# Attention two heads at a time: scores and maxima on row halves of the array, values and denominators on column halves

### What does this kernel compute?

```python
h = _layernorm(x) * (1 + ca) + sa
# _L0_attn_ref(h):
h = norm_scale * x / (rms(x) + EPS) * split_scale
q = (h @ Wq.T).reshape(b, s, H, dh)
k, v = (h @ Wk.T), (h @ Wv.T)            # (b, s, G, dh)
scores = jnp.einsum('bghsd,bgtd->bghst', q, k) / np.sqrt(dh)
attn = jax.nn.softmax(scores, axis=-1)
out = jnp.einsum('bghst,bgtd->bghsd', attn, v)
return x + out @ Wo.T
# then
x = x + ga * attn_out
h = _layernorm(x) * (1 + cb) + sb
x = x + gb * ffn(h)     # argmax router over 8 experts, silu(g) * u, down
```

### Which lines change?

Heads are taken in pairs, one of each group, so that eight rounds replace 16 steps per batch. The rows of Wq and the columns of Wo are loaded in an order that puts the two heads of a round on partitions 0 to 63 and 64 to 127. The scores of a round are four products for each head (high by high, low by high, high by low, ones by the maximum) on 64 rows, and the maxima one product for each head on 64 rows; the two heads write two banks. One exponential and one reduction serve both. Values and a block of ones are multiplied by the probabilities on 64 columns for each head, which gives outputs and denominators with queries along the bank; VectorE takes the reciprocal of the denominators and multiplies, with nothing turned. Scores have one buffer of two banks instead of two of one bank. Two buffers instead of one hold the input rows x. The lists of steps are new.

```diff
-    STEPS = HEADS * TPB
-    MK = DH + TPB
+    ROUNDS = HPG * TPB
+    half_of = lambda g: slice(g * DH, (g + 1) * DH)
...
-            ps = [att.enter_context(nc.psum_tensor(f"bank{i}", [P, 512], f32)) for i in range(8)]
-            ST, O, X = ps[0:2], ps[2:4], ps[4:8]
+            banks = lambda name, n: att.enter_context(nc.psum_tensor(name, [P, n, 512], f32))
+            st, od, turned, mx = (banks(name, 2) for name in ("st", "od", "turned", "mx"))
+            ST, O = [[two[:, i, :] for i in range(2)] for two in (st, od)]
+            X = [turned[:, 0, :], turned[:, 1, :], mx[:, 0, :], mx[:, 1, :]]
...
-            qa = pair("qa", [P, HEADS, S], f32r)
-            qb = pair("qb", [P, HEADS, S], f32r)
-            ka = pair("ka", [P, GROUPS, S], f32r)
-            kb = pair("kb", [P, GROUPS, S], f32r)
-            va = pair("va", [P, TPB, GROUPS, DH + 1], f32)
-            k_hi = sa_("k_hi", [P, S], f32r)
-            prob = sa_("prob", [P, 2, S], f32)
-            inv = sa_("inv", [P, TPB], f32)
-            o_cols = sa_("o_cols", [DH + 1, S], f32)
-            o_row = sa_("o_row", [P, TPB, P], f32)
-            o_t = sa_("o_t", [P, HEADS // 2, S], f32)
+            q_hi = pair("q_hi", [P, HPG, S], f32r)
+            q_lo = pair("q_lo", [P, HPG, S], f32r)
+            q_max = pair("q_max", [P, HPG, S], f32r)
+            k_hi = pair("k_hi", [P, S], f32r)
+            k_lo = pair("k_lo", [P, S], f32r)
+            va = pair("va", [P, TPB, GROUPS, DH], f32)
+            prob = sa_("prob", [P, 2, GROUPS, S], f32)
+            od_raw = sa_("od_raw", [P, 2, S], f32)
+            inv = sa_("inv", [P, S], f32)
+            o_t = sa_("o_t", [P, HPG, S], f32)
+            ones_v = sa_("ones_v", [P, DH], f32)
+            ones_r = sa_("ones_r", [P, P], f32r)
...
+            PREP_STEPS = ["t0", "t1", "q0", "k", "q1", "v"]
+            MAX_STEPS = names("m", TPB) + ["mt0"] + [f"m{TPB + t}" for t in range(TPB)] + ["mt1"]
+            prologue = ["t0", "t1", "q0", "k", "m0", "q1", "m1", "v", "m2", "m3", "mt0"]
+            MAX = [[[(0, "m4")], [(0, "m5")], [(0, "m6")], [], [], [(1, "m0")], [(1, "m2")], [(1, "m4")]]]
+            PREP = [[[], [], [(0, "m7"), (0, "mt1")], [], [(1, "t0"), (1, "t1"), (1, "q0"), (1, "k")],
+                     [(1, "q1"), (1, "m1")], [(1, "m3"), (1, "v"), (1, "mt0")], []]]
+            for b_ in range(1, B):
+                n_ = b_ + 1
+                more = n_ < B
+                MAX.append([[(b_, "m5")], [(b_, "m6")], [(b_, "m7")]]
+                           + ([[(n_, "m0")], [(n_, "m1")], [(n_, "m2")], [(n_, "m3")], [(n_, "m4")]] if more else [[]] * 5))
+                PREP.append([[(n_, "t0"), (n_, "t1")], [(n_, "q0"), (n_, "k")], [(b_, "mt1")], [(n_, "q1")], [],
+                             [(n_, "v")], [(n_, "mt0")], []] if more else [[], [], [(b_, "mt1")]] + [[]] * 5)
...
+            WO_AT = 2
+            CLOSE_T = [None] + [6] * (B - 2) + [5]
...
+                wo_heads = io["L0_attn_Wo"].rearrange("(o p) (g i c) -> o i p g c", p=P, g=GROUPS, i=HPG)
+                for o in range(KD):
+                    for i in range(HPG):
+                        sp.dma_start(wo_raw[:, o, i * P:(i + 1) * P].rearrange("p (g c) -> p g c", g=GROUPS),
+                                     wo_heads[o, i]).then_inc(raw_loaded, 16)
...
+                wq_heads = io["L0_attn_Wq"].rearrange("(g i c) d -> g c i d", g=GROUPS, i=HPG)
+                for g in range(GROUPS):
+                    act.dma_start(wq_raw[half_of(g), :, :], wq_heads[g]).then_inc(raw_loaded, 16)
...
-                def prep_q(p, g):
-                    wait(act, prep_pe, f"q{g}", p)
-                    if g == 0:
-                        w(act, scored, STEPS * (p - 1))
-                    for i in range(HPG):
-                        for r in (0, DH):
-                            A(qa[p % 2][r:r + DH, HPG * g + i, :], X[0][i * DH:(i + 1) * DH, :], ACT.Copy).then_inc(prep_act.sem, 1)
+                def prep_q(p, r):
+                    wait(act, prep_pe, f"q{r}", p)
+                    A(q_hi[p % 2][:, r, :], X[0], ACT.Copy).then_inc(prep_act.sem, 1)
                 def prep_k(p):
                     wait(act, prep_pe, "k", p)
-                    for g in range(GROUPS):
-                        for dst in (ka, kb):
-                            A(dst[p % 2][0:DH, g, :], X[1][g * DH:(g + 1) * DH, :], ACT.Copy).then_inc(prep_act.sem, 1)
-                    wait(act, prep_dve, "k1", p - 1)
-                    A(k_hi[DH:P, :], X[1][DH:P, :], ACT.Copy).then_inc(prep_act.sem, 1)
+                    A(k_hi[p % 2][:, :], X[1], ACT.Copy).then_inc(prep_act.sem, 1)
                 def prep_v(p):
                     wait(act, prep_pe, "v", p)
-                    w(act, pved, STEPS * (p - 1))
-                    A(va[p % 2][:, :, :, 0:DH], X[1][:, :].rearrange("p (t g c) -> p t g c", t=TPB, g=GROUPS),
-                      ACT.Copy).then_inc(prep_act.sem, 1)
-                def copy_o(n, hh):
-                    act.wait_ge(pved, STEPS * n + (hh + 1) * TPB)
-                    w(act, o_by_row, HEADS * n + hh)
-                    A(o_cols[:, :], O[hh % 2][0:DH + 1, :], ACT.Copy).then_inc(o_copied, 1)
-                def evacuate_o(n, j):
-                    act.wait_ge(o_turned, 2 * n + j + 1)
-                    wait(act, close_pe, "wo1", n - 1)
-                    A(o_t[:, j, :], O[1][:, :], ACT.Copy).then_inc(o_live, 1)
+                    A(va[p % 2][:, :, :, :].rearrange("p t g c -> p (t g c)"), X[1], ACT.Copy).then_inc(prep_act.sem, 1)
+                def copy_od(n, r):
+                    act.wait_ge(pved, 4 * (HPG * n + r + 1))
+                    w(act, normed, HPG * n + r)
+                    A(od_raw[:, :, :].rearrange("p o s -> p (o s)"), od[:, :, :].rearrange("p o s -> p (o s)"), ACT.Copy).then_inc(od_copied, 1)
...
+                both = lambda two: two.rearrange("p g s -> p (g s)")
                 for b in range(B):
-                    for s in range(STEPS):
-                        act.wait_ge(scored, STEPS * b + s + 1)
-                        w(act, pved, STEPS * b + s - 1)
-                        A(prob[:, s % 2, :], ST[s % 2][:, :], ACT.Exp, scale=SCALE).then_inc(exped, 1)
+                    for s in range(ROUNDS):
+                        act.wait_ge(scored, GROUPS * (ROUNDS * b + s + 1))
+                        A(both(prob[:, s % 2, :, :]), both(st[:, :, :]), ACT.Exp, scale=SCALE).then_inc(exped, 1)
...
+                    if step.startswith("mt"):
+                        wait(dve, max_pe, step, p)
+                        V.tensor_tensor(q_max[p % 2][:, i, :].rearrange("r (t c) -> r t c", t=TPB),
+                                        X[2][:, i * P:(i + 1) * P].unsqueeze(1).to_broadcast([P, TPB, P]), mask[:, :, :],
+                                        ALU.mult).then_inc(max_dve.sem, 1)
+                    elif step[0] == "m":
+                        wait(dve, max_pe, step, p)
+                        V.tensor_reduce(neg_max[:, i // TPB, :].rearrange("p (g c) -> p g c", g=GROUPS)[:, :, i % TPB], mx[:, :, :],
+                                        AX.X, ALU.max, negate=True).then_inc(max_dve.sem, 1)
...
-                def norm(b, hh):
-                    acc = O[hh % 2][:, 0:TPB * (DH + 1)].rearrange("p (t c) -> p t c", t=TPB)
-                    dve.wait_ge(o_by_row, HEADS * b + hh + 1)
-                    w(dve, normed, HEADS * b + hh)
-                    V.reciprocal(inv[:, :], acc[:, :, DH]).then_inc(inverted, 1)
-                    dve.wait_ge(inverted, HEADS * b + hh + 1)
-                    w(dve, o_turned, 2 * b + hh // 2)
-                    V.tensor_tensor(o_row[:, :, (hh % 2) * DH:(hh % 2 + 1) * DH], acc[:, :, 0:DH],
-                                    inv[:, :].unsqueeze(2).to_broadcast([P, TPB, DH]), ALU.mult).then_inc(normed, 1)
+                        wait(dve, prep_act, "k", p)
+                        V.tensor_tensor(k_lo[p % 2][:, :], X[1], k_hi[p % 2][:, :].bitcast(f32), ALU.subtract).then_inc(prep_dve.sem, 1)
+                def norm(n, r):
+                    dve.wait_ge(od_copied, HPG * n + r + 1)
+                    w(dve, normed, HPG * n + r)
+                    V.reciprocal(inv[:, :], od_raw[:, 1, :]).then_inc(inverted, 1)
+                    dve.wait_ge(inverted, HPG * n + r + 1)
+                    wait(dve, close_pe, "wo1", n - 1)
+                    V.tensor_tensor(o_t[:, r, :], od_raw[:, 0, :], inv[:, :], ALU.mult).then_inc(normed, 1)
+                def norm_last():
+                    n, r = B - 1, HPG - 1
+                    dve.wait_ge(pved, 4 * (HPG * n + r + 1))
+                    w(dve, normed, HPG * n + r)
+                    for j in range(2):
+                        c_ = slice(j * S // 2, (j + 1) * S // 2)
+                        V.reciprocal(inv[:, c_], O[1][:, c_]).then_inc(inverted, 1)
+                    for j in range(2):
+                        c_ = slice(j * S // 2, (j + 1) * S // 2)
```

(193 more changed lines are left out.)

146 lines of the change are left out of this document (51 added, 95 removed).

### What does the profiler show before the change?

One profiled execution on the slowest core, in us unless ns is written; L12 is line 12 of the kernel. 1 busy time (PEld: TensorE's weight loads), 2 busy tenths in 40 slices (PEclk: granted clock), 3 DMA queues, 4 the chain that ended last, 5 costly groups with the idle time before them and its releaser, 6 DMA issues. The chain is left out here.

```text
span 400.0 us, 5318 instructions
## 1 busy us (share of the span) xinstructions
PE 324.3 (81%) x1429; PEld 221.7 (55%) x1430; DVE 230.6 (58%) x483; ACT 199.4 (50%) x364; POOL 169.9 (42%) x142
## 2 busy tenths in 40 slices
PE   4368886799997999989999835009999999999991
PEld 1246333454655447554564625008888888888870
DVE  4646553577383745637342443435777788788850
ACT  2635544854746755464336321055666666666630
POOL 5104145042524550504135240335577777777641
PEclk9857599999998999999999985558999999999998
DMA  7434527960391127203103531013233333333220
GB/s 229 165 97 155 193 98 253 365 229 0 57 369 34 53 90 215 49 6 94 52 0 54 146 53 52 0 24 93 71 95 93 94 101 93 104 101 98 90 69 0
DMA packets 32873, 42.33 MB, mean 106 GB/s; under 512 B 6953, under 2 KB 24493, under 8 KB 32852
## 3 DMA queue, kind: packets, MB, share of 16 engines
q1 hardware_dynamic: 26676, 30.13, 24.6%
q0 software_dynamic: 4560, 11.16, 9.3%
q10 hardware_dynamic: 1616, 0.80, 0.7%
HBM read 33.19 MB, written 11.90 MB: 113 GB/s over the span
## 5 line engine op out<-in xcount | busy, mean ns | idle before, releaser
L1083 PE MATMUL bank<-prob,va 128*65 128x512 f32 x128 | 69.1, 623 | 5.4 <-ACT prob L638 5.3
L739 DVE TENSOR_REDUCE neg_max<-bank 128x1 f32<-128x512 f32 x64 | 41.6, 686 | 25.0 <-PE bank L981 24.4
L1070 PE MATMUL bank<-qa,ka 128*128 128x512 f32 x64 | 52.2, 815 | 2.5 <-DVE qb L733 2.5
L638 ACT ACTIVATE prob<-bank 128x512 f32<-128x512 f32 x64 | 37.9, 594 | 28.7 <-PE bank L1071 28.5
L1288 PE MATMUL fbank<-w_down,a_t 128*128 x184 | 43.5, 379 | 0.8 <-ACT a_t L1322 0.8
L1232 POOL DMA_INDIRECT out_dram<-yb,idx x23 | 31.8, 1380 | 26.0 <-DVE yb L1389 20.1
L1366 DVE TENSOR_TENSOR wg_lo<-w_gate,wg_hi 128x1024 fp32r<-128x1024 f32 x23 | 28.2, 1225 | 23.9 <-issue 14.5
L1217 POOL DMA_INDIRECT hg<-h_d,idx x23 | 30.8, 1340 | 19.2 <-DMA idx<-slots_d 9.7
L1288 PEld LDWEIGHTS fbank<-w_down,a_t 128*128 128x128 f32 x184 | 34.8, 189 | 6.4 <-issue 1.0
L1317 ACT ACTIVATE sg<-fbank 128x512 f32<-128x512 f32 x23 | 13.8, 598 | 41.0 <-PE fbank L1263 41.0
L471 POOL DMA_INDIRECT slots_d<-token,slot x16 | 15.9, 996 | 42.6 <-DVE slot L819 39.0
(11 more groups left out here) (191 smaller groups left out, 713.4 us busy)
## 6 DMA issues: line engine op xcount, KB each, us to landing
w_gate<-L_ffn_gate_w_dram SPq DMA_DIRECT2D x8, 512.0 KB, 8.0
w_up<-L_ffn_up_w_dram SPq DMA_DIRECT2D x8, 512.0 KB, 8.9
w_down<-L_ffn_down_w_dram SPq DMA_DIRECT2D x8, 512.0 KB, 8.1
xh_d<-w_down SPq DMA_DIRECT2D x4, 512.0 KB, 7.0
x<-xh_d SPq DMA_DIRECT2D x4, 512.0 KB, 6.0
res_d<-mod_d SPq DMA_DIRECT2D x1, 2048.0 KB
res_d<-x SPq DMA_DIRECT2D x4, 512.0 KB, 6.3
h_d<-crow SPq DMA_DIRECT2D x4, 512.0 KB, 3.3
```

What stands on the lines that cost most here:

```text
L638: A(prob[:, s % 2, :], ST[s % 2][:, :], ACT.Exp, scale=SCALE).then_inc(exped, 1)
L739: V.tensor_reduce(neg_max[:, i:i + 1], X[2 + i % 2][:, :], AX.X, ALU.max, negate=True).then_inc(prep_dve.sem, 1)
L1070: T.matmul(ST[s % 2][:, :], ka[b % 2][:, hh // HPG, c], qa[b % 2][:, hh, :], start=True, stop=False)
L1083: T.matmul(O[hh % 2][0:DH + 1, :], va[b % 2][:, t, hh // HPG, :], prob[:, s % 2, :], start=(t == 0), stop=(t == TPB - 1)).then_inc(pved, 1)
```

### What were the times without the change?

| | before |
|---|---|
| median of 3 runs | 402.78 us |
| profiled execution | 401.71 us, span 400.0 us |
| TensorE busy | 324.3 us (81%) |
| VectorE busy | 230.6 us (58%) |
| ScalarE busy | 199.4 us (50%) |
| GpSimd busy | 169.9 us (42%) |
| chain that ended last | TensorE 30% of the span |

### What did the forecast say?

The prediction took TensorE to bound the attention stage (busy 52.89 of 55 us). From 402.8 us it took 23 us removed and 8 us added, 387.8 us in sum; it forecast 388 us, 8 times in 10 between 369 and 409.

### Did it help?

New time over old: 1.0238, so slower.

The changed kernel takes 411.72 us (median of 4 runs, 411.42 to 412.4) against 403.03 us: 1.0238 of the time before, 95% interval 1.0209 to 1.0267. It is slower by some 8.7 us where 388 us was forecast. Some executions of a kernel fall in a state that is some per cent slower; times and ratios here leave them out (403.9 us with copies for the reciprocals, where one recorded expectation has 405.6 us, with them in).

A forecast was written before the change was run, and what follows sets the result against it.

The forecast's parts named there:

- VectorE and ScalarE have slack, so the reciprocals and the changes of shape together cost about 8 us, a guess.: Attention: array-mode changes three times a round plus VectorE's 512-element reciprocals add 8 us; VectorE and ScalarE busy 22.74 and 27.26 of 55 us.
- Halves work at the same time, so scores and weighing keep their price.: Attention on TensorE: concurrent halves need the same array passes, so weighing stays near 69.1 us and score products near 75.9 us.
- Half of the maxima gives 8 us.: Attention's maxima products: 64 passes become 32, saving about 8 us net of overlap, from 23.1 us for 58.
- The transposes give 11 us.: Attention on TensorE: all transposes of outputs and normalised rows, 6.7 and 4.9 us, disappear, saving 11 us.
- Fewer copies before the first score give 4 us.: Before the first score: five or six small ScalarE copies of Q and K disappear, saving about 4 us.
- The rival, row halves one after the other at 425 us,: Attention on TensorE: serial row halves add 128 score passes, +30 us, and maxima save nothing; about 425 us; no separate chance given.

### Why was the prediction wrong?

The main cause is VectorE's queue, whose instructions start in the order in which they were put there. With reciprocals of 512 elements and waits for GpSimd ahead of the reductions that TensorE needs next, TensorE stands for up to 3 us at a time, and its products behind such a wait often run at half the clock. With copies in place of the reciprocals (so without the division) and the waits moved behind the reductions the kernel took 398.6 us instead of 411.7, 1.1% less than before the change. The time from the first score to the last weighing fell by 16.3 us, of which 5 are waits of TensorE and 11 its busy time, for the same products at a clock of 0.95 of full speed instead of 0.90; some 5 us were lost again behind the attention.

- *VectorE and ScalarE have slack, so the reciprocals and the changes of shape together cost about 8 us, a guess.* This is the step that failed. VectorE was busy 22.7 of 55 us before, and after the change 104 of 195 us in the whole attention; its load was never the limit. Its order was. Each reduction of maxima now uses both banks, so the next maxima can't start until it is done, and whatever stands ahead of it in the queue is added to TensorE's path: 3.34 us for a reciprocal, 5.7 us of waiting for GpSimd's power. TensorE's waits between the first score and the last weighing rose from 15.8 to 26.4 us (length less busy time); by what ended them, those for VectorE rose from 7.2 to 19.0 us, those for ScalarE fell from 8.8 to 3.5, so the single buffer of scores that ScalarE empties isn't what cost. With copies and the new order the waits for VectorE were 12.9 us.
- *The clock was in no term.* It fell from 0.97 to 0.90 of full speed over the attention, with several stretches at 1.2 instead of 2.4 GHz; 0.03 of 183.7 us and 0.10 of 194.8 us are at most 5.5 and 19.5 us lost, 14 us more, part of it while TensorE stood anyway. Four of the stretches come right behind a wait of 2.5 to 3.1 us, three for VectorE and one for GpSimd. With only the order of VectorE's queue changed, a wait of 2.55 us went, and the Wo products behind it took 3.69 us instead of 6.73. But a wait doesn't settle it: with full-array products for the weighing the same Wo products took 3.69 us behind a wait of 2.49 us. And one stretch at half clock, from about 200 us, has only a wait of 0.86 us ahead of it, behind small router products. So how much of the lost clock is due to the waits stays open.
- *Halves work at the same time, so scores and weighing keep their price.* The first half was right: pairs of row halves start every 0.24 us, pairs of column halves every 0.91 us, about as one full product does (0.23 and 0.96 us). The second was not: a round without maxima takes 3.01 us, the two steps it replaces 2.64, and 32 times 0.37 us is 12 us. With full-array products for weighing alone it stayed at 3.04 us, with full-array products everywhere it was 2.65: what costs is row halves beside another shape, and most of it is seen at the changes between them. The Trainium skill, "TensorEngine Tiling (Array Packing)", section "Tiling Modes", says that changing the tiling mode, not the tile, drains the engine; the trace agrees, at about 0.36 us for a round with two changes. The trace of before had the price: a lone 64-row product between other shapes started 0.32 us after the one ahead of it and held the next one back by 0.43 us, where two in a row start about 0.24 us apart.
- *Half of the maxima gives 8 us.* The maxima pair stands beside the scores in the same shape and adds 0.22 us to a round (3.23 us with it). But counted by the distances between starts in the attention, scores, weighing and maxima together came to 116 us before (58 of the 64 maxima in it) and 117 us after (56 of its 64), at the lower clock: what the halved maxima save goes into the changes of shape and the clock.
- *The transposes give 11 us.* They gave about 7.3: busy times of overlapping matmuls were added, where the distances between starts are 4.0 and 3.3 us.
- *Fewer copies before the first score give 4 us.* 2.7 us: the first score came at 40.0 instead of 42.7 us.
- *The rival, row halves one after the other at 425 us,* did not happen. The kernel became slower in another way, which the forecast had put into its guess of 8 us.

Counted by starts, the 11.1 us that the attention lost are 10.7 us more of waits, 3.2 us more for the Wo products, 3.2 us for projections, router and other small products and 1.3 us for scores, weighing and maxima, less 7.3 us of transposes.

How the 13 us divide between reciprocals and order is only roughly known: 403.9 us with copies alone and 406.1 us with the new order alone, with intervals of 0.5% to either side. The full weight of the changes of shape in the time isn't settled either: with copies, new order and full-array products in place of all halves the kernel took 396.0 us, 2.6 us less than with halves, with twice the maxima to compute.

### What carries over to other kernels?

An engine's busy share says nothing of what its queue holds up: for every long or waiting instruction that a change puts into an in-order queue, find the next instruction behind it that the bounding engine waits for, and add the delay there. Price halves of the array by the distance between starts at each change of shape, and put products of the same shape side by side. Where TensorE is made to wait for microseconds, look at the granted clock right behind the wait, and allow for products at half speed there.

### What did the runs show of the hardware?

VectorE's reciprocal of 128x512 elements took 3.34 us, a copy of the same size, from and to the same tiles, 0.43 us in the median:
```profile
L743 DVE RECIPROCAL inv<-od_raw x7: 3335/3344/3354, 64.7 to 217.9; 128x512 f32<-128x512 f32 x7
```
```profile
L743 DVE COPY inv<-od_raw x7: 415/427/2376, 61.7 to 203.8; 128x512 f32<-128x512 f32 x7
```
The Trainium skill, "VectorE: DVE Perf Modes", section "Walkthrough: the 8-slice pipeline in each mode", says that the reciprocal is an iterative division with a repeat count of 8; the measured ratio to the copy is 7.8. Whether the count sets the time, no run shows. The reciprocal of 128x4 elements took 0.18 us before the change and gave no hint of it.

The multiplication behind it, of 128x512 elements, took from 0.69 to 2.44 us, the longest while GpSimd multiplied rows:
```profile
220.78 2.37 POOL L473 TENSOR_TENSOR crow<-crow,mod_c 128x1024 f32<-128x1024 f32 x1 [3.79 <-ACT crow L578]
221.25 2.44 DVE L746 TENSOR_TENSOR o_t<-od_raw,inv 128x512 f32<-128x512 f32 x1
```
No run separates the two, so that GpSimd slowed it is only likely.
